# Edge steps of a graph network: ring of spare banks, f32r products of h, part of the finds in the node stage

## What was changed

The edge steps take the manner of the node stage: `rounds` with tiles p, i, n, a (previous, current, next, after next), transposed rows, messages and rows of h in spare banks used in turn (four in steps 0 and 1, six in step 2, where the bank of the candidate and the outputs join). ScalarE evicts all four messages with their biases, so that the bias matmuls go, and VectorE lays from these copies in SBUF. Most buffers become double. In steps 0 and 1 h is split into f32r parts and its three products take three passes each. Two of the four finds of a tile (all four for the first three tiles) move into the node stage, behind the locates. `z*h` is on VectorE in all steps (before, on GpSimd in step 1).

```diff
+        OF_PARITY = [(ET + 1) // 2, ET // 2]
+        FOUND_BEFORE = 3
+        FOUND_COLUMNS = 2
+        FINDS = [(t, c) for t in range(ET) for c in range(CH) if t < FOUND_BEFORE or c < FOUND_COLUMNS]
+        def finds_until(n):
+            first = sum(t % 2 == n % 2 for t, _ in FINDS)
+            return first + (CH - FOUND_COLUMNS) * sum(t % 2 == n % 2 for t in range(FOUND_BEFORE, n + 1))
...
-                    def locate(t, c):
-                        if t is not None:
-                            nc.gpsimd.indirect_dma_start(
-                                out=where[:, :], out_offset=bass.IndirectOffsetOnAxis(ap=column(last_all, t, c), axis=0),
-                                in_=column(rows_all, t, c), in_offset=None,
-                                bounds_check=NPAD - 1, oob_is_err=False).then_inc(l_scattered, 16)
-                    def body(p, i, n, a):
+                    def locate(n):
+                        nc.gpsimd.indirect_dma_start(
+                            out=where[:, :], out_offset=bass.IndirectOffsetOnAxis(ap=last_all[:, n:n + 1], axis=0),
+                            in_=rows_all[:, n:n + 1], in_offset=None,
+                            bounds_check=NPAD - 1, oob_is_err=False).then_inc(l_scattered, 16)
+                    def find(n):
+                        t, c = FINDS[n]
+                        if n == 0:
+                            pool.wait_ge(l_scattered, 16 * ECOL)
+                        nc.gpsimd.indirect_dma_start(
+                            out=at_all[:, t * CH + c:t * CH + c + 1], out_offset=None, in_=where[:, :],
+                            in_offset=bass.IndirectOffsetOnAxis(ap=src_all[:, t * CH + c:t * CH + c + 1], axis=0),
+                            bounds_check=NPAD - 1, oob_is_err=False).then_inc(at_found[t % 2], 16)
+                    PLACES = 6
+                    FIND_FROM = -(-ECOL // PLACES) * PLACES
+                    assert FIND_FROM + len(FINDS) <= PLACES * (ET + 3)
+                    def place(i, k):
+                        n = PLACES * (i + 2) + k
+                        if n < ECOL:
+                            locate(n)
+                        elif FIND_FROM <= n < FIND_FROM + len(FINDS):
+                            find(n - FIND_FROM)
+                    def body(k, p, i, n, a):
                         gather(n, 3)
                         gather(n, 0)
                         rstd(out_norm[0], p, out_ready[0])
+                        place(k, 0)
                         gather(n, 2)
                         rstd(out_norm[1], p, out_ready[1])
                         rstd(x1_norm[0], n, x1_ready[0])
-                        locate(p, 3)
-                        locate(n, 2)
+                        place(k, 1)
+                        place(k, 2)
+                        place(k, 3)
                         rstd(x1_norm[1], n, x1_ready[1])
                         gather(n, 1)
                         rstd(e_norm, i, ex1_ready)
-                        locate(n, 0)
-                        locate(n, 1)
-                    every_round(body)
-                    pool.wait_ge(l_scattered, 64 * ET)
+                        place(k, 4)
+                        place(k, 5)
...
+            MESSAGE_OF_STEP = [[1, 0, 2, 3], [1, 0, 2, 3]]
+            EVICT_OF_STEP = [[1, 0, 2, 3], [1, 0, 2, 3]]
+            SPLIT_H = [True, True, False]
...
+                SPARE_OF_STEP = [
+                    [
+                        ("g", 1, (g_lo_ready, 1, n0, 0)),
+                        ("t1", 1, (e_ready, KT, n0, 0)),
+                        ("t0", 1, (e_ready, KT, n0, 1)),
+                        ("t2", 1, (e_ready, KT, n0, 2)),
+                        ("t3", 1, (e_ready, KT, n0, 3)),
+                        ("rows", -1, (hrow_ready, 1, n0, 0)),
+                    ],
+                    [
+                        ("g", 1, (g_lo_ready, 1, n0, 0)),
+                        ("hn", 0, (t1_ready, 1, n0, 0)),
+                        ("in", 0, (t2_ready, 1, n0, 0)),
+                        ("t1", 1, (e_ready, KT, n0, 0)),
+                        ("t0", 1, (e_ready, KT, n0, 1)),
+                        ("t2", 1, (e_ready, KT, n0, 2)),
+                        ("t3", 1, (e_ready, KT, n0, 3)),
+                        ("i", 0, (gate_ready, 1, 0, 0)),
+                        ("j", 0, (yo_ready, 1, 0, 0)),
+                    ],
+                ]
+                SPARE = SPARE_OF_STEP[1 if final else 0]
+                USES = [name for name, _, _ in SPARE]
+                spare_banks = banks[2:8] if final else banks[4:8]
+                assert 2 * len(SPARE) % len(spare_banks) == 0
+                def spare(name, t):
+                    k = USES.index(name)
+                    return spare_banks[(len(SPARE) * (t.odd - SPARE[k][1]) + k) % len(spare_banks)]
+                def hn_bank(t):
+                    return spare("hn", t) if final else banks[2]
+                def in_bank(t):
+                    return spare("in", t) if final else banks[3]
...
+                        def edge_round(p, i, n, a):
+                            gather(n, 3, first=False)
+                            find(a, 2)
+                            gather(a, 2, first=True)
+                            find(a, 3)
+                            gather(a, 0, first=False)
+                            gather(a, 1, first=False)
+                        def last_round(p, i, n, a):
+                            gather(a, 3, first=True)
+                            rstd(p)
+                            gather(a, 0, first=False)
+                            gather(a, 2, first=False)
+                            gather(a, 1, first=False)
+                            scatter(p, 1, first=True)
+                            scatter(p, 0, first=False)
+                            scatter(p, 3, first=False)
+                            scatter(p, 2, first=False)
+                        every_round(last_round if final else edge_round)
...
+                        def evict(t, kind):
+                            if t is not None:
+                                act.wait_ge(t_full, KT * (n0 + t.n) + message_place[kind] + 1)
+                                if kind == 0:
+                                    if not (isinstance(t.n, int) and t.n < 2):
+                                        act.wait_ge(a_ready, na + t.n)
+                                    to = msg[t.par]
+                                else:
+                                    freed(act, laid, 3 * (n0 + t.n - 1) + kind)
+                                    to = kept[kind - 1]
+                                nc.scalar.activation(to[:, :], spare(f"t{kind}", t)[:, :], ACT.Identity,
+                                                     bias=b(f"et{kind}")).then_inc(e_ready, 1)
...
+                        def high_h(t):
+                            if t is not None:
+                                act.wait_ge(h_loaded[t.par], 16 * (half0[t.par] + t.half + 1))
+                                for full in (r_full, z_full, hn_full):
+                                    freed(act, full, n0 + t.n - 1)
+                                nc.scalar.activation(h_hi[t.par][:, :], h[t.par][:, :], ACT.Copy).then_inc(h_hi_ready, 1)
...
+                        def edge_round(p, i, n, a):
+                            high_g(n)
+                            update_gate(p)
+                            high_h(i)
+                            candidate(p)
+                            high_a(i)
+                            evict(n, 1)
+                            evict(n, 0)
+                            evict(n, 2)
+                            evict(n, 3)
+                            reset_gate(i)
+                            h_rows(p)
+                        def last_round(p, i, n, a):
+                            gate(p)
+                            high_g(n)
+                            reset_gate(i)
+                            update_gate(i)
+                            evict(n, 1)
+                            evict(n, 0)
+                            candidate(i)
+                            evict(n, 2)
+                            evict(n, 3)
+                            out_rows(p)
+                            high_a(n)
...
+                        def lay(t, kind):
+                            if t is not None:
+                                v.wait_ge(e_ready, KT * (n0 + t.n) + evict_place[kind] + 1)
+                                if kind == 1:
+                                    v.wait_ge(aux_loaded[t.par], 32 * (half0[t.par] + t.half + 1))
+                                    v.wait_ge(e_ready, KT * (n0 + t.n) + evict_place[0] + 1)
+                                else:
+                                    v.wait_ge(laid, 3 * (n0 + t.n) + kind - 1)
+                                v.sem_inc(v_passed, 1)
+                                nc.vector.copy_predicated(msg[t.par][:, :], mask[t.par][:, kind - 1, :],
```

(194 more changed lines are left out.)

525 lines of the change are left out of this document (227 added, 298 removed).

## The program it belongs to

```python
x = layernorm(x + residual_gnn(x))            # ef per edge, segment_max, MLP
for _ in range(3):                            # the edge steps
    t = einsum('nd,kod->kno', h, W_et) + b_et # four kinds of message
    msg = t[etypes, src]
    a = segment_sum(msg, dst)
    h = gru_cell(a, h)                        # r, z, n from a and from h
gate = sigmoid(concat([h, features]) @ i_w.T + i_b)
x = layernorm(x + gate * (h @ j_w.T + j_b))
```

## Baseline

| what | value |
|---|---|
| median of 3 runs | 3332.4 us (3329.72 to 3334.2) |
| profiled execution, its own time | 3332.9 us |
| span of that execution | 3330.9 us |
| TensorE busy (share of span) | 3067.0 us (92%) |
| VectorE busy | 2683.4 us (81%) |
| ScalarE busy | 2042.9 us (61%) |
| GpSimd busy | 2250.0 us (68%) |
| find, one indirect DMA on GpSimd, x196 | 1032 ns |
| gather, one, x588 | 1050 ns |
| scatter of the output, one, x196 | 1082 ns |
| power for the last norm, one, x49 | 1062 ns |
| low part of the sum a, 128x512 on VectorE, one | 684 ns |
| scans of the sum, 1700 to 2150 us (step 0) | 42 |
| scans of the sum, 2800 to 3250 us (step 2) | 34 |
| matmuls, 1700 to 2150 us (step 0) | 1582 |
| matmuls, 2250 to 2700 us (step 1) | 1799 |

### Its profile

The page is one execution under the profiler, slowest core; times in us unless marked ns, Lnnn a source line. Parts: engine busy times, 40 slices in busy tenths (PEclk is TensorE's granted clock), DMA queues, the critical chain, the costliest instruction groups (busy, mean ns, idle before and its releaser), DMA issues. The chain is left out here.

```text
span 3330.9 us, 60484 instructions
## 1 busy us (share of the span) xinstructions
PE 3067.0 (92%) x15337; PEld 2140.3 (64%) x15337; DVE 2683.4 (81%) x6069; ACT 2042.9 (61%) x3824; POOL 2250.0 (68%) x2704
## 2 busy tenths in 40 slices
PE   6999999999999999999588888889999799998995
PEld 4777777777777777777355555556666466666664
DVE  6998988998989989988367777768888577777775
ACT  4888888888888888888243434434444344444443
POOL 4677677676676776775677777456666467777774
PEclk9999999999999999999799999989999899999998
DMA  3444444444444444443244444444455444344432
GB/s 90 122 130 116 128 128 117 134 125 118 136 124 119 136 122 120 132 119 110 89 129 120 129 125 128 116 131 149 151 151 153 114 121 120 115 117 121 123 115 65
DMA packets 366641, 408.54 MB, mean 123 GB/s; under 512 B 55067, under 2 KB 237889, under 8 KB 366422
## 3 DMA queue, kind: packets, MB, share of 16 engines
q1 hardware_dynamic: 316374, 332.96, 32.1%
q0 software_dynamic: 50176, 74.63, 10.3%
HBM read 216.99 MB, written 193.15 MB: 123 GB/s over the span
## 5 line engine op out<-in xcount | busy, mean ns | idle before, releaser
L1116 POOL DMA_INDIRECT g<-table,at_all x588 | 617.4, 1050 | 248.4 <-issue 181.9
L112 PE MATMUL bank<-h,wt 128*128 128x512 f32 x1470 | 671.7, 593 | 0.0
L1240 DVE COPY_PREDICATED msg<-mask,bank 128x512 f32<-128x512 uint8 x441 | 323.8, 734 | 158.9 <-PE bank L131 144.7
L112 PEld LDWEIGHTS bank<-h,wt 128*128 128x128 f32 x1470 | 273.6, 191 | 238.8 <-issue 234.3
L118 PE MATMUL bank<-g_hi,w_hi 128*128 128x512 f32 x588 | 294.8, 501 | 8.5 <-DVE g_lo L1232 8.5
L489 POOL DMA_INDIRECT xd<-x_rows,dst_all x196 | 223.0, 1138 | 106.0 <-issue 106.0
L1126 POOL DMA_INDIRECT out_rows<-for,last_all x196 | 212.1, 1082 | 106.1 <-ACT for L1182 59.4
L672 DVE SCALAR_TENSOR_TENSOR bank<-bank,bs,r 128x512 f32<-128x512 f32 x294 | 219.5, 747 | 71.9 <-ACT r L528 71.9
L497 POOL DMA_INDIRECT where<-rows_all,last_all x196 | 217.0, 1107 | 85.1 <-issue 85.1
L112 PE MATMUL bank<-x1T,wt 128*128 128x512 f32 x588 | 270.1, 595 | 0.7 <-ACT x1T L523 0.7
L1175 ACT ACTIVATE g_hi<-bank 128x512 fp32r<-128x512 f32 x147 | 88.0, 599 | 285.5 <-PE bank L136 285.5
(11 more groups left out here) (152 smaller groups left out, 8551.9 us busy)
## 6 DMA issues: line engine op xcount, KB each, us to landing
table<-hr SPq DMA_DIRECT2D x196, 256.0 KB, 2.5
h<-state SPq DMA_DIRECT2D x147, 256.0 KB
mask<-mask_d SPq DMA_DIRECT2D x147, 192.0 KB, 3.1
xr<-x_rows SPq DMA_DIRECT2D x98, 256.0 KB, 3.9
table<-x1r SPq DMA_DIRECT2D x98, 256.0 KB
out_rows<-or SPq DMA_DIRECT2D x98, 256.0 KB, 2.6
state<-hn SPq DMA_DIRECT2D x98, 256.0 KB, 2.6
table<-hrow SPq DMA_DIRECT2D x98, 256.0 KB, 2.6
```

Source lines behind the costliest of these rows:

```text
L112: return nc.tensor.matmul(o, w(name, rows), operand, start=first, stop=last)
L1116: nc.gpsimd.indirect_dma_start(out=g[u][:, c, :], out_offset=None, in_=tables[s][:, :], in_offset=bass.IndirectOffsetOnAxis(ap=column(at_a ...
L1240: nc.vector.copy_predicated(msg[:, :], mask[i.par][:, kind - 1, :], t_bank[kind % 2][:, :]).then_inc(msg_ready, 1)
```

## Timing with the edit

New time over old: 0.9647, so faster.

The changed kernel takes 3206.7 us (median of 4 runs, 3199.9 to 3246.0) against 3333.0 us: ratio 0.9647, 95% interval 0.9568 to 0.9726. Its profiled execution took 3199.9 us with a span of 3197.8 us, 133.1 us under the span before.

A forecast was written before the change was run, and what follows sets the result against it. GpSimd was taken to limit step 0, waits between engines steps 1 and 2. Step 0 -80, step 1 -15, step 2 -40, earlier finds -10, node stage +10: about -135 us, giving 3195 us, 8 in 10 between 3115 and 3270.

The forecast's parts named there:

- GpSimd limits step 0: Edge step 0: four finds and four gathers in sequence, some 10.5 us a round; with the change about -80 us.
- two finds fewer relieve it: Edge step 0: the change takes two finds a round out, so GpSimd falls to about 7.9 us.
- The 7.9 us for six DMAs: Edge step 0: GpSimd's expected time a round once two finds are taken out, about 7.9 us.
- hand-offs, at 9.2 us: Steps 0 and 1: VectorE works some 8.4 us a round; with hand-offs between engines the round is 9.2 us.
- In steps 1 and 2 nobody is full: Before the change, VectorE works 7.2 and 10.4 us a round, TensorE 9.0 and 12.0; the rest is waiting.
- the -15 forecast: Edge step 1: round from 9.5 us to 9.2 us, about -15 us over 49 rounds.
- Step 2 was to gain 40 us: Edge step 2: without bias passes TensorE 11.1 us, GpSimd about 12 us, round 12.4 us from 13.2; -40 us.
- The node stage was to pay 10 us by later norms: Node stage: two more indirect DMAs a round, 2.6 us, fit into a 3.8 us wait; some norms later, +10 us.
- The finds ahead of step 0 were to save 10 us: Before step 0: finds of the first three tiles no longer stand ahead of it, -10 us.
- The way to a slower kernel that was named: Node stage: added DMAs delay norms, +127 us; steps 0 and 1 stay at 10.6 us; about 3450 us; slower 0.06.

## Review

### Why the kernel came out 126 us faster, and where the forecast missed

The main cause is GpSimd's queue in step 0, together with the new order of work that can use its relief. Of the 133 us between the two traces, step 0 gave 97 us, step 1 gave 40 us by passes taken from a full TensorE, step 2 took 22 us back, and the stretches between gave the rest.

In the kernel before, step 0 issued eight indirect DMAs a round, back to back, and took 10.91 us. Its groups of GpSimd in 1700 to 2100 us (count, busy us and mean ns, idle before) fill the 400 us:

```profile
L1116 POOL DMA_INDIRECT g<-table,at_all x147 | 158.8, 1080 | 48.3 <-issue 43.6 <-DMA at_all<-where,src_all 4.7
L1102 POOL DMA_INDIRECT at_all<-where,src_all x147 | 149.6, 1018 | 44.8 <-issue 44.8
```

Moving half of the finds to the node stage alone brought it to 9.95 us and the kernel to 3284.6 us (48 us less). The rest of the change, with the finds left in step 0 (but for those of the first three tiles), took 11.87 us there and 3342.5 us in all (10 us more): its eight DMAs still filled the queue, and a gather took 1.29 us in place of 1.08, a find 1.12 in place of 1.02. Both together took 8.88 us and 3206.7 us. Over 48 rounds of step 0 that is 46 us gained, 46 us lost and 97 us gained. So neither part explains the 126 us alone, and some 88 us come only from having both.

Step by step:

- That GpSimd limits step 0 and that two finds fewer relieve it: right, with -97 us measured for -80 forecast. The 7.9 us for six DMAs was too low, though, and so was the idea that hand-offs, at 9.2 us, would be the new limit. The six take about 8.6 us, since a gather takes 1.15 us and a find 1.29 us, and GpSimd still fills the round of 8.88 us.
- "In steps 1 and 2 nobody is full": wrong for step 1. The window it was read from, 2250 to 2700 us, runs past the end of step 1 (last scan at 2620 us). Inside the step TensorE is busy all the time, and the round is 9.07 us, not 9.5 (the row below: kernel before, stretch, length, then busy time of PE). A full TensorE was to lose its bias passes and a part of the h products, and it did: -40 us for the -15 forecast, down to 8.24 us. The forecast added about 1 us of hand-offs to the work of the engines; next to none of it showed, with TensorE busy for 8.17 and VectorE for 8.01 of the 8.24 us. With full f32 products of h the step took 8.46 us, so 0.6 of the 0.83 us are the new order with its bias passes gone, and 0.22 us are the split.

```profile
2250.00:2550.00 300.00, 300.00 (x1254) 195.18 (x1253) 241.73 (x363) 147.39 (x231) 183.45 (x165) 1.00 0.51 151
```

- Step 2 was to gain 40 us from a shorter TensorE round; it lost 21.6 us. This is the step that failed. TensorE did fall, from 11.96 to 11.50 us of work (the forecast's 12.0 less three bias passes of 0.24 us is 11.3, not its 11.1), but it was not the limit. In the changed order GpSimd's queue and a loop through it are close to the round: power of the norm, gathers, transposes, low part, moments, variance, power. Leaving out one output scatter, one of eight DMAs a round, did not shorten the round (13.47 us); putting moments and variance ahead of the low part, which opens the loop, gave 13.20 us, where runs with the changed kernel's own step 2 took 13.44 to 13.60 us. GpSimd's DMAs there went from 1.07 and 1.09 us to 1.19 and 1.13 us; with some of VectorE's inputs left in PSUM the gathers were back at 1.03 us, but the round stayed at 13.42 us. So the loss of 0.45 us a round against the kernel before is only in part explained. What held step 2 at 13.15 us in the kernel before was not tested; its trace shows TensorE waiting 43.4 of 450 us, 1.3 us a round, for VectorE's new h.
- The node stage was to pay 10 us by later norms. It paid 9.9 us, but not by that step: its rounds stayed at 31.47 us, and the delay is one of the first round, where six locates at the head of the queue put off the first gather by 7.0 us.
- The finds ahead of step 0 were to save 10 us: the way from the node stage to step 0 is 14.3 us shorter. The end, 10.2 us shorter, was not in the sum.

The forecast of 3195 us lies close to 3207 us by luck, because the errors cancel: steps 0 and 1 gave 43 us more than forecast, step 2 62 us less, start, end and the stretches between the rest. The way to a slower kernel that was named, a node round longer by 2.6 us, did not occur.

### What to carry to other kernels

Place a window inside one stage before reading an engine's load from it: one that runs over a stage's end turned a full TensorE into one with time to spare. When a change has two parts, ask which queue is full and whether the other part lengthens that queue; here the larger part was a loss in step 0 (11.87 us a round for 10.91) until the smaller one had relieved GpSimd. And in a queue that runs in order, look for what a small operation stands ahead of: a 1 us power ahead of the gathers tied four engines into a loop of a whole round.

### What the hardware showed that was not expected

An indirect DMA on GpSimd takes 1.00 us where no VectorE operation with both inputs in SBUF runs beside it, and up to 3.4 us where several of these follow each other. Step 0 of the changed kernel has 274 such DMAs: the 52 whose first microsecond lies beside none of these operations took 1.00 us in the mean, the 110 whose first microsecond lies wholly beside them 1.38 us. Beside a gather that started at 1672.70 us and took 3.36 us, VectorE ran:

```profile
1672.68 0.70 DVE L1414 SCALAR_TENSOR_TENSOR en<-ez,en 128x512 f32<-128x512 f32 x1
1673.28 0.70 DVE L1379 TENSOR_TENSOR a_lo<-a,a_hi 128x512 fp32r<-128x512 f32 x1
1673.88 0.70 DVE L1428 TENSOR_TENSOR new_h<-ezh_,en 128x512 f32<-128x512 f32 x1
1674.49 0.74 DVE L1363 COPY_PREDICATED msg<-mask,kept 128x512 f32<-128x512 uint8 x1
1675.38 0.75 DVE L1363 COPY_PREDICATED msg<-mask,kept 128x512 f32<-128x512 uint8 x1 [0.15 <-DVE msg L1363]
```

A round of steps 0 and 1 now has nine of these operations, where before it had three and two. The gathers of step 1 take 1.40 us in the mean, where before they took 1.01; it costs nothing there, as GpSimd has only four a round. With some of VectorE's inputs left in PSUM, the gathers of step 2 went from 1.19 back to 1.03 us. The Trainium skill, page "SBUF — State Buffer", section "Who interferes with whom", says that a VectorE instruction with two SBUF inputs contends with a GpSimd instruction that reads SBUF. The trace agrees, with these 1.00 and 3.36 us.

The stalls depend on how the two queues fall together. Step 0 of the changed kernel has five DMAs above 2 us in its profiled run and took 8.88 us a round; a run that leaves out an output scatter in step 2, and so has the same step 0, has ten, and took 9.11 us. This fits the wide spread of the changed kernel's times (46 us, against 4.5 us before), which was not examined further.

With the finds put back, the granted TensorE clock over 1700 to 2100 us of step 0 was 0.87 in the mean instead of 1.00. TensorE works 299 of 400 us there and waits 99.8 us for gathers, in 24 of some 34 rounds and for up to 6.9 us. The clock goes back and forth between its two levels: it was 0.50, the lower one (1.2 GHz), from 1781.3 to 1788.1 us, and 1.00 (2.4 GHz) from there to 1808 us. TensorE had waited for a gather from 1778.3 to 1784.8 us, and the clock fell within that wait.
